# New instruction orders on four engines of a gated-memory and mixture-of-experts layer, and pad rows written later

## What was changed

Each engine's order in a step is another one; arithmetic, tiles, buffers and the number of sends stay. GpSimd sends a chunk's rows one step later, one pair before and one behind the two statistics chains, and catches up from step 16 on. VectorE runs the chunk's statistics and low halves first, then the residual, and does the remaining splits (from step 7 on all of them) behind the gates. ScalarE turns the normed rows early and makes the keys late. TensorE does the expert logits before the states. The pad writes move from steps 6 to 12 to the place just before tile 4's rows are loaded; the write of the zero rows moves from step 6 to step 3.

```diff
--- before.py
+++ after.py
@@ -55,6 +55,7 @@
 AHEAD = 2
 LAG = 5
 ROWS = 4
+ROUTED = 6
 PIECES = (0, 0, 1, 4, 3, 3, 3, 2, 2, 2, 2, 2, 2, 2, 2, 2)
 assert sum(PIECES) == NPIECE
 NE = 4
@@ -391,16 +392,11 @@
                     load_x(n + 1, 1 - par)
                 for j in splits(n + 1):
                     load_piece(j)
-                if 6 <= n < 6 + E - 1:
-
-                    e = n - 6
-                    if e == 0:
-                        sp.wait_ge(setup_dve, 18)
-                        sp.wait_ge(setup_pool, 3)
-                        sp.dma_start(out[TOK:TOK + TILE, :].rearrange("(p c) d -> p (c d)", c=2),
-                                     zrow).then_inc(zrow_out, 16)
-                    sp.dma_start(sent[e * CAP:e * CAP + TILE, :].rearrange("(p c) w -> p (c w)", c=2),
-                                 pad[:].rearrange("p c w -> p (c w)")).then_inc(pad_out, 16)
+                if n == 3:
+
+                    sp.wait_ge(setup_pool, 3)
+                    sp.dma_start(out[TOK:TOK + TILE, :].rearrange("(p c) d -> p (c d)", c=2),
+                                 zrow).then_inc(zrow_out, 16)
                 if n == NCH + 1:
 
                     sp.wait_ge(early_done, 1)
@@ -446,6 +442,9 @@
 
             for i in range(2, NT):
                 if i == NE:
+                    for e in range(E - 1):
+                        sp.dma_start(sent[e * CAP:e * CAP + TILE, :].rearrange("(p c) w -> p (c w)", c=2),
+                                     pad[:].rearrange("p c w -> p (c w)")).then_inc(pad_out, 16)
                     sp.wait_ge(wide_done, 1)
                     for m in range(NCH - ROWS, NCH):
                         scattered(sp, m)
@@ -468,35 +467,53 @@
             pool.memset(pad[:], 0.0).then_inc(setup_pool, 1)
             pool.wait_ge(setup_pool, 1)
 
+            def norm(m, moments, ve, rs, shift, got, mid, end, last, used, ago):
+
+                reached(pool, got, m)
+                reached(pool, used, m - ago - 1)
+                pool.tensor_scalar(ve, moments[:, :, 1], EPS, None, ALU.add)
+                pool.tensor_scalar(shift, moments[:, :, 0], -1.0, None, ALU.mult).then_inc(S[mid], 1)
+                reached(pool, mid, m)
+                pool.tensor_tensor(rs, ve, minus_half[:].to_broadcast([P, B]), ALU.pow).then_inc(S[end], 1)
+                reached(pool, end, m)
+                pool.tensor_tensor(shift, shift, rs, ALU.mult).then_inc(S[last], 1)
+
+            def norm_chunk(m):
+
+                s = m % 2
+                norm(m, moments1, ve1, rs1[s], shift1[s], "moments1_done", "ve1_done", "rs1_done", "shift1_done",
+                     "res_done", 1)
+
+            def norm_residual(m):
+
+                norm(m, moments2, ve2, rs2, shift2, "moments2_done", "ve2_done", "rs2_done", "shift2_done",
+                     "xm_done", 0)
+
+            def send(m, b):
+
+                if m == 0:
+                    pool.wait_ge(setup_dve, 18)
+                for name in ("token_done", "xm_done", "gates_done", "slot_i_done"):
+                    reached(pool, name, m)
+                for k in range(2):
+                    at_bk = slot_i[:, m % ROWS, 2 * b + k:2 * b + k + 1]
+                    pool.indirect_dma_start(
+                        out=sent, out_offset=bass.IndirectOffsetOnAxis(ap=at_bk, axis=0),
+                        in_=row[:, m % ROWS, b, :], in_offset=None).then_inc(row_out[m % ROWS], 16)
+
             def step(n):
 
-                par = n % 2
-                for lag, moments, ve, rs, shift, got, mid, end, last, used, ago in (
-                        (0, moments1, ve1, rs1[par], shift1[par], "moments1_done", "ve1_done", "rs1_done",
-                         "shift1_done", "res_done", 1),
-                        (3, moments2, ve2, rs2, shift2, "moments2_done", "ve2_done", "rs2_done", "shift2_done",
-                         "xm_done", 0)):
-                    if active(n, lag):
-
-                        m = n - lag
-                        reached(pool, got, m)
-                        reached(pool, used, m - ago - 1)
-                        pool.tensor_scalar(ve, moments[:, :, 1], EPS, None, ALU.add)
-                        pool.tensor_scalar(shift, moments[:, :, 0], -1.0, None, ALU.mult).then_inc(S[mid], 1)
-                        reached(pool, mid, m)
-                        pool.tensor_tensor(rs, ve, minus_half[:].to_broadcast([P, B]), ALU.pow).then_inc(S[end], 1)
-                        reached(pool, end, m)
-                        pool.tensor_tensor(shift, shift, rs, ALU.mult).then_inc(S[last], 1)
-                if active(n, 5):
-                    m = n - 5
-                    for name in ("token_done", "xm_done", "gates_done", "slot_i_done"):
-                        reached(pool, name, m)
-                    for b in range(B):
-                        for k in range(2):
-                            at_bk = slot_i[:, m % ROWS, 2 * b + k:2 * b + k + 1]
-                            pool.indirect_dma_start(
-                                out=sent, out_offset=bass.IndirectOffsetOnAxis(ap=at_bk, axis=0),
-                                in_=row[:, m % ROWS, b, :], in_offset=None).then_inc(row_out[m % ROWS], 16)
+                if LAG < n <= NCH:
+                    send(n - LAG - 1, 0)
+                if active(n, 0):
+                    norm_chunk(n)
+                if active(n, 3):
+                    norm_residual(n - 3)
+                if LAG < n <= NCH:
+                    send(n - LAG - 1, 1)
+                if n >= NCH:
+                    send(n - LAG, 0)
+                    send(n - LAG, 1)
                 if n == 2:
 
                     pool.wait_ge(setup_pool, 4)
@@ -674,32 +691,34 @@
 
             def step(n):
 
+                if active(n, 1):
+                    chunk_high(n - 1)
                 if 1 < n <= NCH + 1:
                     last_column(n - 1)
-                if active(n, 1):
-                    chunk_high(n - 1)
-                for j in splits(n)[0:1]:
-                    split_high(j)
+                if active(n, 4):
+                    normed_transposed(n - 4)
                 if active(n, 1):
                     chunk_residual(n - 1)
                 if active(n, 5):
                     exponential(n - 5)
-                if 1 <= n < NCH:
-                    chunk_keys(n - 1)
-                for j in splits(n)[1:2] if len(splits(n)) > 2 else ():
+                for j in splits(n)[0:1]:
                     split_high(j)
                 if active(n, 2):
                     chunk_values(n - 2)
-                if active(n, 4):
-                    normed_transposed(n - 4)
-                for j in splits(n)[2:] if len(splits(n)) > 2 else splits(n)[1:]:
+                for j in splits(n)[1:2]:
                     split_high(j)
                 if active(n, 0):
                     chunk_normalise(n)
+                for j in splits(n)[2:3]:
+                    split_high(j)
                 if n == NCH + 1:
                     high_tile(0)
+                if 1 <= n < NCH:
+                    chunk_keys(n - 1)
                 if active(n, 3):
                     normalise(n - 3)
+                for j in splits(n)[3:]:
+                    split_high(j)
                 if active(n, 2):
                     reads_high(n - 2)
 
@@ -931,28 +950,26 @@
                     chunk_stats(n)
                 if active(n, 5):
                     largest(n - 5)
-                if active(n, 3):
-                    carry(n - 3)
-                if active(n, 0):
-                    moments(n)
-                if active(n, 5):
-                    choose(n - 5)
                 if active(n, 1):
                     chunk_low(n - 1)
                 if n == NCH + 1:
                     reached(v, "xcol_done", NCH - 1)
                     v.tensor_copy(xnT[:, 1, (NCH - 1) % 2, :, :, P:P + 1].rearrange("p b k t -> p (b k) t"),
                                   zcol[:]).then_inc(S["xlo_done"], 1)
+                if active(n, 0):
+                    moments(n)
+                if active(n, 5):
+                    choose(n - 5)
+                if active(n, 3):
+                    residual(n - 3)
+                for j in splits(n)[0:1] if n <= ROUTED else ():
+                    split_low(j)
+                if active(n, 3):
+                    carry(n - 3)
+                if active(n, 3):
+                    residual_stats(n - 3)
                 if active(n, 1):
                     chunk_queries(n - 1)
-                if active(n, 3):
-                    residual(n - 3)
-                for j in splits(n)[0:1]:
-                    split_low(j)
-                if active(n, 3):
-                    residual_stats(n - 3)
-                if active(n, 5):
-                    weigh_gates(n - 5)
                 if active(n, 3):
                     residual_moments(n - 3)
                 if n == NCH + 1:
@@ -960,7 +977,9 @@
                 if active(n, 2):
```

(10 more changed lines are left out.)

## What the kernel has to compute

```python
# x: (2, 2048, 256); 4 heads of 64; 8 experts, top 2, F = 1024
def attn(o):                                   # o = layernorm(x)
    v = o @ W_write.T
    # per head, over chunks: a linear recurrence with a decaying state W
    inter = einsum('bij,bcj->bci', W, rk_c) * g_p
    S = einsum('bcd,bkd->bck', rk_c, wk_c)     # wk: rk shifted by one token
    intra = einsum('bck,bkd->bcd', S * M, v_c)
    W = g_C * W + einsum('bci,bcj->bij', v_c * g_w, wk_c)
    return o + (alpha * (inter + intra)) @ W_read.T

def ffn(x):                                    # x = layernorm(x)
    probs = softmax(x @ gate_w.T); p, idx = top_k(probs, 2)
    h = gelu(x @ w1[idx] + b1[idx])
    return sum(p * (h @ w2[idx] + b2[idx]))

x = x + attn(layernorm(x))
x = x + ffn(layernorm(x))
```

## The kernel as it stood

| what | before |
|---|---|
| median of 3 runs | 580.96 us |
| profiled execution | 579.32 us, span 577.5 us |
| granted TensorE clock | 0.985 of full speed |
| busy: PE, DVE, ACT, POOL | 532.7, 457.7, 332.8, 243.4 us |
| 100 to 110 us, of 10 us: PE, DVE, ACT, POOL busy | 8.98, 9.12, 8.47, 8.37 us |
| the same stretch: DMA share, rate | 0.73, 235 GB/s |
| 140 to 150 us: PE busy, clock | 7.99 us, 0.83 |
| sent_rows<-pad | 7 writes of 265 KB |
| sent_rows<-arena (GpSimd sends) | 64, mean 1020 ns |
| load of tile 4's rows issued / turn of tile 3 | 210.30 us / 211.8 us |

### Profiler output for the unedited kernel

One profiled execution on the slowest core, in us unless ns is written; L12 is line 12 of the kernel. 1 busy time (PEld: TensorE's weight loads), 2 busy tenths in 40 slices (PEclk: granted clock), 3 DMA queues, 4 the chain that ended last, 5 costly groups with the idle time before them and its releaser, 6 DMA issues.

```text
span 577.5 us, 17639 instructions
## 1 busy us (share of the span) xinstructions
PE 532.7 (92%) x5246; PEld 417.3 (72%) x5246; DVE 457.7 (79%) x1408; ACT 332.8 (58%) x841; POOL 243.4 (42%) x275
## 2 busy tenths in 40 slices
PE   7788899897988977999999999999999999999991
PEld 7667777786777655777777777777777777777770
DVE  5889999998877789777787877787777887877761
ACT  5889888898735743454545444544454545444540
POOL 2425778887655632332233222333332333222333
PEclk8999999999899999999999999999999999999996
DMA  5667776867234442544443344444444443445432
GB/s 160 208 211 227 252 257 218 264 200 256 75 104 113 124 75 39 82 65 70 69 65 61 61 68 75 78 75 75 69 72 68 66 65 56 68 68 75 76 48 27
DMA packets 85097, 63.34 MB, mean 110 GB/s; under 512 B 54224, under 2 KB 77392, under 8 KB 85008
## 3 DMA queue, kind: packets, MB, share of 16 engines
q1 hardware_dynamic: 71328, 43.94, 30.0%
q0 software_dynamic: 13392, 18.27, 17.2%
q10 hardware_dynamic: 288, 0.00, 0.0%
HBM read 37.56 MB, written 24.62 MB: 108 GB/s over the span
## 4 chain that ended last, share of the span: by engine, by line
PE 60%; DVE 13%; POOL 9%; issue 8%; DMA 5%; ACT 2%; SPq 1%; another core or an unknown queue 0%; DVEq 0%; ACTq 0%; POOLq 0%
PE psum L1514 27%; PE psum L1529 18%; PE psum L1531 9%; POOL sent_rows L497 4%; DMA out<-arena,tile_in 2%; POOL tiny L487 2%; DVE arena L911 1%; DVE weights L775 1%; DMA arena<-sent_rows 1%; POOL tiny L484 1%; PE psum L1424 1%; PE psum L1334 1%; PE psum L1417 1%; PE psum L1345 1%; POOL out L528 1%
## 5 line engine op out<-in xcount | busy, mean ns | idle before, releaser
L1514 PE MATMUL psum<-arena,weights 128*128 128x256 f16 (+1 forms) x2208 | 278.7, 248 | 3.5 <-ACT arena L733 2.1
L1514 PEld LDWEIGHTS psum<-arena,weights 128*128 x2208 | 186.9, 98 | 81.9 <-issue 6.5
L733 ACT ACTIVATE arena<-psum,b_cur 128x256 f32<-128x256 f32 (+1 forms) x368 | 131.7, 424 | 157.7 <-PE psum L1514 119.9
L528 POOL DMA_INDIRECT out<-arena,tile_in x71 | 115.4, 1625 | 251.2 <-DVE arena L1157 147.0
L1529 PE MATMUL psum<-weights,arena 128*128 x568 | 214.7, 379 | 4.2 <-DVE arena L1144 3.9
L1531 PE MATMUL psum<-weights,arena 128*128 x568 | 154.8, 273 | 0.0
L1144 DVE TENSOR_TENSOR arena<-arena 128x512 f16<-128x512 f32 x142 | 99.6, 701 | 4.9
L497 POOL DMA_INDIRECT sent_rows<-arena,tiny x64 | 65.3, 1020 | 26.0 <-issue 18.3
L1142 DVE CAST arena<-arena 128x512 f16<-128x512 f32 x142 | 61.5, 433 | 7.3 <-ACT arena L733 6.6
L1529 PEld LDWEIGHTS psum<-weights,arena 128*128 128x128 f16 x568 | 55.5, 98 | 11.2 <-issue 5.3
L1531 PEld LDWEIGHTS psum<-weights,arena 128*128 128x128 f16 x568 | 55.6, 98 | 4.6 <-issue 0.2
(11 more groups left out here) (172 smaller groups left out, 643.4 us busy)
## 6 DMA issues: line engine op xcount, KB each, us to landing
weights<-in_experts SPq DMA_DIRECT2D x32, 512.0 KB, 4.5
arena<-sent_rows SPq DMA_DIRECT2D x100, 64.0 KB
arena<-in_b SPq DMA_DIRECT2D x46, 128.0 KB
arena<-in_x SPq DMA_DIRECT2D x16, 256.0 KB, 3.2
out<-arena SPq DMA_DIRECT2D x16, 256.0 KB
arena<-sent_rows SPq DMA_DIRECT2D x84, 32.0 KB
sent_rows<-pad SPq DMA_DIRECT2D x7, 265.0 KB
tile_in<-sent_rows SPq DMA_DIRECT2D x71, 4.5 KB, 3.0
```

The lines of the kernel that those rows point to most:

```text
L528: pool.indirect_dma_start(out=out, out_offset=bass.IndirectOffsetOnAxis(ap=at_u, axis=0), in_=yout[:, u % 4], in_offset=None, compute_op=A ...
L733: last = a.activation(act[:, g % 2, m * n:(m + 1) * n], ps_h[:, g % 2, m * n:(m + 1) * n], ACT.Gelu_apprx_tanh, scale=1.0 / WSCALE, bias=b ...
L1514: last = pe.matmul(ps_h[:, f % 2, mm * n:(mm + 1) * n], w1_of(e_of[i], k, lo, per * (f - GROUP[i]) + mm), turned[:, i % 2, part, k, 0:n], ...
```

## Timing with the edit

Run time went up by 2.6%.

The kernel after takes 595.91 us (median of 4 runs, 594.75 to 596.43) beside 581.24 us of the kernel before (4 runs). The ratio is 1.0261, with a 95% interval of 1.0229 to 1.0292. The profiled execution took 594.75 us, with a span of 593.0 us, 15.5 us more than before. Busy times hardly moved (PE 536.3, DVE 458.5, ACT 333.6, POOL 249.9 us); the granted TensorE clock fell from 0.985 to 0.967.

A forecast was written before the change was run, and what follows sets the result against it. GpSimd was taken to pace about 83 to 134 us, TensorE afterwards; some 0.65 us saved over six or seven steps, together about 4.2 us, with pads nearly hidden, gave 576.5 us, range 571.5 to 581.5 us.

The forecast's parts named there:

- The earlier steps are VectorE's, and their work is unchanged: Steps before n = 8, with three splits: VectorE was said to set their pace, with unchanged work and no gain counted.
- Some 0.65 us less per step from n = 8 on: Steps n = 8 to 14: each falls from 10.3 to 9.64 us, together about 4.2 us of gain.
- TensorE's 9.64 us: Predicted new pace of the loop: the spacing of successive projections where GpSimd no longer holds TensorE.
- GpSimd loses its wait behind the splits, and sends are little hurt: GpSimd's step: about 1.9 us of waiting behind VectorE's splits goes, leaving some 8.4 us; sends beside splits hardly slow.
- The 1.33 us send: GpSimd send read as having no split beside it, compared with 1.35 us beside a double split to call sends little hurt.
- The pads: Pad writes, 7 times 265 KB, before tile 4's rows: 8 to 9 us, nearly hidden, as the rows are turned later.
- The slower side that was named: TensorE waiting for late keys, gates or sends, or pads delaying tile 4: half a microsecond over ten steps, about 586 us; chance 0.13.

## Looking back

### Why the prediction was wrong

- **Main cause of the slowdown.** ScalarE's copy of the turned normed rows was moved ahead of the residual and of every weight split. It waits for TensorE's turn, which stands behind the projection in TensorE's queue, so it hangs ScalarE's whole step behind both. With this one line back at its old place the changed kernel took 585.43 us instead of 595.91; beside the kernel before, timed with each, the loss fell from 14.7 to 6.1 us. The same move alone made the kernel before 6.2 per cent slower (615.82 us). The Trainium skill, page "PSUM — Partial Sum Buffer", section "Engine vs sequencer instructions", says that the queues of ScalarE, VectorE and GpSimd are strictly first in, first out; the trace agrees: while the copy waited 1.52 us, the residual and split behind it did not start.
- **"The earlier steps are VectorE's, and their work is unchanged."** This was the step that failed: the prediction put the loss there at nothing. The work was unchanged, but three steps went from 9.8 to 10.8 us to 14.3 to 14.7 us. VectorE's first split waited 2.26 us for ScalarE's, and the state and the scores stood behind it. TensorE then idled, and the reads took 1.97 us instead of 1.09 us, with the granted clock at 0.74 in that step. The steps up to step 8 cost 13.1 us. All of VectorE's splits put late, with ScalarE's order as changed, gave back about 3.6 us (590.48 us).
- **"Some 0.65 us less per step from n = 8 on."** This term, 4.2 us of gain in all, failed too. The six steps from 8 to 14 took 62.08 us instead of 60.65. The new loop of projection, turn, copy and the rest of ScalarE's step lasts 10.35 us and took GpSimd's place as the pace. The step of before was also taken too long: two of these six steps had taken 9.75 us, and their mean was 10.11 us, not 10.3. That the eight steps to step 16 came out even (82.78 and 83.13 us) was luck: one step of the kernel before took 12.84 us, and 10.36 us after. With the copy back and all splits late the six steps took 59.63 us, 0.17 us less each, and steps of about 9.6 and 10.2 us alternated; so TensorE's 9.64 us was reached in every other step only.
- **"GpSimd loses its wait behind the splits, and sends are little hurt."** Neither half came true. The wait moved: over the kernel the chains' first addition fell by 4.9 us, but their last multiplication rose by 5.8 us and the sends by 7.2 us. The 1.33 us send that was read as one without any split had begun at 145.25 us, inside the split of 144.42 to 145.63 us, so it was hurt as well. A step's first send takes 1.08 us without a split and took 1.95 us when begun early in one. The Trainium skill, page "SBUF — State Buffer", section "Who interferes with whom", says that a VectorE operation with two inputs in SBUF contends with GpSimd operations that read SBUF. For the additions the trace agrees, 1.21 us beside a split and 0.22 us elsewhere; the sends were held here too.
- **The pads were judged rightly.** Tile 4's rows were loaded 9.4 us after the first pad write was issued (224.40 to 233.77 us), where 8 to 9 us were estimated. The part behind the last projection took 396.7 us instead of 397.6 us with the pads written there.
- **The slower side that was named** (late keys, gates, sends or pads, about 586 us) had the kind of cause, waits between queues, but neither the line nor the size: half a microsecond a step was assumed, and 3.6 to 4.5 us were lost in each of three early steps.
- **The tail and what stays open.** From step 16 to the last projection the changed kernel lost 3.7 us. ScalarE's copy of the reads began 2.9 us after their last matmul had ended (182.25 - 179.34), before 1.0 us (167.72 - 166.68), and the projection behind it took 3.78 us instead of 1.99. With ScalarE's and VectorE's orders of before, but the new sends, TensorE order and pads, this copy began 6.7 us late and the kernel took 590.03 us, although its early steps were good again. All six kernels with the new sends, TensorE order and pads began it 2.6 to 6.7 us late, the two without them 1.0 and 1.7 us. Which of the three is the cause stays open; no run took them apart.

### What to carry to other kernels

In an in-order queue, an instruction moved ahead costs what it waits for, and all that stands behind it pays. Before moving one up, look on the timeline at when its producer ends in the same step, and follow what hangs on the instructions that it overtakes, on other engines too. Orders of several engines are a set: here one line back gave 8.6 us, but putting the splits late as well gained nothing more, and undoing two engines' orders left the tail 6.9 us longer than before. And take the pace of a loop from all its steps: the mean of six was 10.11 us where one pair of rows gave 10.3.

### What the runs showed of the hardware that was not expected

In this case an indirect DMA that GpSimd issues while a weight split is under way, a VectorE operation with two inputs in SBUF, is held until that split ends. In the timeline of the kernel after, 114 to 119 us, the send begins in the second split and ends 0.95 us after that split:

```profile
114.91 1.22 DVE L794 SCALAR_TENSOR_TENSOR weights<-weights 128x1024 f16<-128x1024 f32 x1
115.04 1.14 POOL L479 TENSOR_TENSOR tiny<-tiny 128x2 f32<-128x2 f32 x1
116.13 1.21 DVE L794 SCALAR_TENSOR_TENSOR weights<-weights 128x1024 f16<-128x1024 f32 x1
116.34 1.95 POOL L500 DMA_INDIRECT sent_rows<-arena,tiny  x1 [0.17 <-issue]
118.60 0.97 POOL L500 DMA_INDIRECT sent_rows<-arena,tiny  x1 [0.31 <-ACT arena L614]
```

The send beside the split takes 1.95 us, and the next one, beside none, 0.97 us. All nine sends of this kernel that began inside a split took 1.95 us. Only the split under way at the start counted: in the kernel before, a send that had begun at 118.04 us, 0.40 us ahead of a split, took 0.96 us.

TensorE's clock can make an idle stretch dearer than it is long. In the early step from 47.5 to 62.2 us TensorE stood idle 1.23 us and then 1.85 us. The granted clock was 1.00 up to 55.0 us, which is behind the first of the two, 0.50 (1.2 GHz) from 55.5 to 61.5 us, and 1.00 (2.4 GHz) again from 62.0 us, after the reads. In that stretch the two groups of reads took 1.8 us more than before.
